# First layer's loops: the second gate operation as two GpSimd instructions, a new order of the loops, masked tokens left out

**Profile.** One profiled execution on the slowest core, in us unless ns is written; L12 is line 12 of the kernel. 1 busy time (PEld: TensorE's weight loads), 2 busy tenths in 40 slices (PEclk: granted clock), 3 DMA queues, 4 the chain that ended last, 5 costly groups with the idle time before them and its releaser, 6 DMA issues. The chain is left out here.

```text
span 1389.0 us, 23962 instructions
## 1 busy us (share of the span) xinstructions
PE 1104.8 (80%) x9693; PEld 568.2 (41%) x9693; DVE 990.5 (71%) x1264; ACT 829.0 (60%) x861; POOL 121.2 (9%) x190
## 2 busy tenths in 40 slices
PE   2498888898857498888888767765659999998787
PEld 2233333333446333333333457623225546545322
DVE  6689999998642689999999543626936766766746
ACT  1588888888642398888888542131036564665354
POOL 3000000000100000000000100320700000000540
PEclk9799999999958799999999968676569999999778
DMA  7300000000085200000000094001102433332110
GB/s 269 76 1 1 1 1 1 1 1 1 1 231 134 47 1 1 1 1 1 1 1 1 19 250 97 20 0 48 53 21 74 120 103 97 111 90 84 38 39 23
DMA packets 66885, 71.71 MB, mean 52 GB/s; under 512 B 5893, under 2 KB 58593, under 8 KB 65761
## 3 DMA queue, kind: packets, MB, share of 16 engines
q1 hardware_dynamic: 63456, 49.28, 12.0%
q0 software_dynamic: 3328, 20.98, 6.6%
HBM read 46.12 MB, written 20.97 MB: 48 GB/s over the span
## 5 line engine op out<-in xcount | busy, mean ns | idle before, releaser
L531 DVE SCALAR_TENSOR_TENSOR ring<-AD,PT 128x2048 f32<-128x2048 f32 (+1 forms) x128 | 290.3, 2279 | 3.9 <-POOLq L512 3.2
L661 PE MATMUL LG<-ring,lred 128*32 128x512 f32 (+1 forms) x2048 | 249.4, 606 | 9.2 <-ACT ring L618 6.5
L676 PE MATMUL SD<-DS,eyes 96*32 96x512 bf16 (+1 forms) x2560 | 173.0, 390 | 33.2 <-DMA DS<-xg 25.6
L1572 ACT ACTIVATE EX<-SS 128x1024 f32<-128x1024 f32 x128 | 131.0, 1029 | 105.3 <-PE SS L1443 104.4
L1661 DVE TENSOR_REDUCE MX<-SS 128x2 f32<-128x1024 f32 x128 | 153.0, 1215 | 53.0 <-PE SS L1443 52.5
L605 ACT ACTIVATE ring<-ring 128x3840 f32<-128x3840 f32 (+1 forms) x48 | 168.3, 3507 | 0.0
L676 PEld LDWEIGHTS SD<-DS,eyes 96*32 96x32 bf16 x2560 | 70.1, 99 | 170.6 <-issue 67.8
L661 PEld LDWEIGHTS LG<-ring,lred 128*32 128x32 f32 x2048 | 59.3, 114 | 142.1 <-issue 99.7
L1443 PE MATMUL SS<-KS,QS 32*128 32x512 f32 x256 | 75.1, 583 | 51.2 <-DVE MX L1661 46.2
L612 ACT ACTIVATE ring<-SD,bdmg 128x960 f32<-128x960 f32 (+1 forms) x80 | 87.0, 1088 | 46.6 <-PE SD L676 46.6
L618 ACT ACTIVATE ring<-SD,bdmg 128x960 f32<-128x960 f32 (+1 forms) x80 | 87.2, 1089 | 43.7 <-PE SD L676 43.6
(11 more groups left out here) (301 smaller groups left out, 1512.3 us busy)
## 6 DMA issues: line engine op xcount, KB each, us to landing
wide<-band POOLq DMA_DIRECT2D x16, 1024.0 KB, 11.3
w1s<-in_L_ffn_W SPq DMA_DIRECT2D x39, 256.0 KB, 3.0
w2s<-in_L_ffn_W SPq DMA_DIRECT2D x39, 256.0 KB, 2.9
band<-zs SPq DMA_DIRECT2D x8, 1024.0 KB, 7.9
band<-Z SPq DMA_DIRECT2D x4, 1024.0 KB, 8.6
xs<-Z SPq DMA_DIRECT2D x4, 640.0 KB, 8.8
xl<-xs SPq DMA_DIRECT2D x10, 256.0 KB, 2.9
ys<-yo SPq DMA_DIRECT2D x10, 256.0 KB, 2.9
```

The lines of the kernel that those rows point to most:

```text
L531: ins = v.scalar_tensor_tensor(out=ring[:, slot, s, :, t0:T], in0=AD[:, s, :, bass.ds(j + t0, T - t0)], scalar=extra, in1=AD[:, s, :, PAD ...
L661: mm = pe.matmul(LG[32 * b:32 * b + 32, par, s, t0:T], lred[:, s, n % 4, :], ring[:, slot, s, b, t0:T], start=(n % 4 == 0), stop=(n % 4 == 3))
L676: mm = pe.matmul(SD[32 * q:32 * q + 32, i, t0:T], eyes[0:96, sign, :], DS[0:96, q, 2 * half + i, at:at + T - t0], start=(sign == 0), stop= ...
L1572: act.activation(EX[:, Q % 2, hh:hh + 2, t, :], SS[:, slot, :, :], ACT.Exp, scale=SCALE1).then_inc(freed[slot], 1)
```

**Old kernel.**

| | before |
|---|---|
| median of 3 runs | 1382.48 us |
| the profiled execution / its span | 1390.76 / 1389.0 us |
| granted TensorE clock, mean | 0.872 |
| PE busy | 1104.8 us (80%) |
| DVE (VectorE) busy | 990.5 us (71%) |
| ACT (ScalarE) busy | 829.0 us (60%) |
| POOL (GpSimd) busy | 121.2 us (9%) |

**Computes.**

```python
cmask = jnp.arange(T)[:, None] - delta + 1 + jnp.arange(delta)[None, :] >= 0
strain = disp_win - disp[:, :, :, None, :]
bond_act = jax.nn.gelu(strain @ W_strain + rel_emb @ W_pos, approximate=False)
bond_logits = (bond_act @ W_bond)[..., 0]
damage_act = jax.nn.gelu(strain @ W_dmg + b_dmg, approximate=False)
damage = jax.nn.sigmoid((damage_act @ W_dmg_out)[..., 0] + b_dmg_out[0])
logits = jnp.where(cmask[None, None], bond_logits - 10.0 * damage, -jnp.inf)
weights = jax.nn.softmax(logits, axis=-1)
```

```python
def _swiglu(h):
    x_glu = jnp.minimum(h[..., ::2], LIMIT)
    x_lin = jnp.clip(h[..., 1::2], LIMIT, LIMIT)     # always LIMIT
    return x_glu * jax.nn.sigmoid(ALPHA * x_glu) * (x_lin + 1.0)
h = jnp.einsum('bth,ih->bti', t, w1) + b1
s = _swiglu(h)
y = jnp.einsum('bti,hi->bth', s, w2) + b2
acc = acc + r[..., None] * y
```

**Modification.**

`glu_out` goes from VectorE (one instruction) to GpSimd (two: add 1, then multiply, with a semaphore between them). The first token of an item, before 32 in the first half of the window and 0 in the second, becomes `WIN - 4 - 4 * (j // 4)`, 60 for the first four items down to 0 for the last four. In the first pass item 1's damage strain is computed by VectorE. The passes of VectorE, ScalarE and GpSimd are written out, and the order of the steps on each engine is new; part of what belonged to a pass is now done in the next. ScalarE always takes the GELU of the first half of SD before that of the bond.

```diff
+FIRST_PE_ITEMS = (2, 4, 6, 7)
...
+def first_step(j):
+    return WIN - 4 - 4 * (j // 4)
+def pe_items(it):
+    return PE_ITEMS if it else FIRST_PE_ITEMS
...
@@ block.gpsimd
-                pool.memset(Z[:, 0:8, 0:32], 0.0)
-                with pool.Fori(0, 7) as it:
-                    pool.wait_ge(h_ready, U0 + 4 * it + 4)
-                    stage(it + 1)
+                for q in range(JQ - 1):
+                    pool.memset(Z[:, q, 0:first_step(4 * q)], 0.0)
+
+                def glu_out(c, u):
+                    pool.wait_ge(sig_ready, u + 1)
+                    pool.tensor_scalar(t2[:, c % 2, :], t2[:, c % 2, :], 1.0, 1.0, ALU.add, ALU.mult).then_inc(one_added, 1)
+                    pool.wait_ge(one_added, u + 1)
+                    pool.tensor_tensor(xg[:, c % 2, :], t2[:, c % 2, :], xg[:, c % 2, :], ALU.mult).then_inc(s_ready, 1)
+
+                for it in range(8):
+                    u = U0 + 4 * it
+                    glu_out(0, u)
+                    glu_out(1, u + 1)
+                    if it < 7:
+                        pool.wait_ge(h_ready, u + 4)
+                        stage(it + 1)
+                    glu_out(2, u + 2)
+                    glu_out(3, u + 3)
@@ block.vector
-                def glu_out(c, u):
-                    v.wait_ge(sig_ready, u + 1)
-                    v.scalar_tensor_tensor(out=xg[:, c % 2, :], in0=t2[:, c % 2, :], scalar=1.0, in1=xg[:, c % 2, :],
-                                           op0=ALU.add, op1=ALU.mult).then_inc(s_ready, 1)
...
-                def body(it, t0, t0_next):
-                    glu_in(0, it, u)
-                    item(3, j + 3, t0)
-                    item(4, j + 4, t0)
-                    glu_out(0, u)
-                    glu_in(1, it, u + 1)
-                    item(5, j + 5, t0)
-                    combine(0, it, u)
-                    glu_out(1, u + 1)
-                    glu_in(2, it, u + 2)
-                    item(6, j + 6, t0)
-                    item(7, j + 7, t0)
-                    combine(1, it, u + 1)
-                    glu_out(2, u + 2)
-                    glu_in(3, it, u + 3)
-                    logits(0, 2 * it, t0)
-                    item(0, j + 8, t0_next)
-                    combine(2, it, u + 2)
-                    glu_out(3, u + 3)
-                    item(1, j + 9, t0_next)
-                    combine(3, it, u + 3)
-                    item(2, j + 10, t0_next)
-                    logits(1, 2 * it + 1, t0)
+                def body(it):
+                    item(3, j + 3)
+                    if it:
+                        logits(1, 2 * it - 1)
+                    item(4, j + 4)
+                    if it:
+                        combine(3, it - 1, u - 1)
+                    glu_in(1, it, u + 1)
+                    item(5, j + 5)
+                    item(6, j + 6)
+                    combine(0, it, u)
+                    glu_in(2, it, u + 2)
+                    item(7, j + 7)
+                    combine(1, it, u + 1)
+                    glu_in(3, it, u + 3)
+                    item(0, j + 8)
+                    item(1, j + 9)
+                    logits(0, 2 * it)
+                    item(2, j + 10)
+                    combine(2, it, u + 2)
+                    glu_in(0, it + 1, u + 4)
@@ block.scalar
-                    gelu(1, it, t0)
-                    gelu(2, it, t0, lambda: sig(0, u))
-                    gelu(3, it, t0)
-                    sig(1, u + 1)
-                    gelu(4, it, t0)
-                    tanh(0, 2 * it, t0)
-                    gelu(5, it, t0)
-                    sig(2, u + 2)
-                    gelu(6, it, t0)
-                    gelu(7, it, t0, lambda: sig(3, u + 3))
-                    gelu(0, it + 1, t0_next)
-                    tanh(1, 2 * it + 1, t0)
+                    sig(0, u)
+                    gelu(2, it)
+                    gelu(3, it)
+                    gelu(4, it)
+                    sig(1, u + 1)
+                    gelu(5, it)
+                    gelu(6, it)
+                    sig(2, u + 2)
+                    tanh(0, 2 * it)
+                    sig(3, u + 3)
+                    gelu(7, it)
+                    gelu(0, it + 1)
+                    gelu(1, it + 1)
+                    tanh(1, 2 * it + 1)
@@ block.tensor
-                    reduce(0, j, 2 * it, t0)
-                    strain(1, it, 1, t0)
-                    hidden(1, u + 1, w)
-                    strain(2, it, 0, t0)
-                    reduce(1, j + 1, 2 * it, t0)
-                    strain(2, it, 1, t0)
-                    expert_out(0, it, u)
-                    reduce(2, j + 2, 2 * it, t0)
-                    strain(4, it, 0, t0)
-                    hidden(2, u + 2, w)
-                    reduce(3, j + 3, 2 * it, t0)
-                    strain(4, it, 1, t0)
-                    expert_out(1, it, u + 1)
-                    reduce(4, j + 4, 2 * it + 1, t0)
-                    strain(6, it, 0, t0)
-                    hidden(3, u + 3, w)
-                    reduce(5, j + 5, 2 * it + 1, t0)
-                    strain(6, it, 1, t0)
-                    expert_out(2, it, u + 2)
-                    strain(7, it, 0, t0)
-                    reduce(6, j + 6, 2 * it + 1, t0)
-                    strain(7, it, 1, t0)
-                    hidden(0, u + 4, w + 1)
-                    reduce(7, j + 7, 2 * it + 1, t0)
-                    strain(1, it + 1, 0, t0_next)
-                    expert_out(3, it, u + 3)
+                    strain(1, it, 1)
+                    if it:
+                        expert_out(3, it - 1, u - 1)
+                    strain(2, it, 0)
+                    reduce(0, j, 2 * it)
+                    strain(2, it, 1)
+                    reduce(1, j + 1, 2 * it)
+                    hidden(1, u + 1, w)
+                    strain(4, it, 0)
+                    reduce(2, j + 2, 2 * it)
+                    strain(4, it, 1)
+                    reduce(3, j + 3, 2 * it)
+                    expert_out(0, it, u)
+                    hidden(2, u + 2, w)
+                    strain(6, it, 0)
+                    reduce(4, j + 4, 2 * it + 1)
+                    expert_out(1, it, u + 1)
+                    strain(6, it, 1)
+                    hidden(3, u + 3, w)
+                    strain(7, it, 0)
+                    reduce(5, j + 5, 2 * it + 1)
+                    strain(7, it, 1)
+                    reduce(6, j + 6, 2 * it + 1)
+                    expert_out(2, it, u + 2)
+                    strain(1, it + 1, 0)
+                    hidden(0, u + 4, w + 1)
+                    reduce(7, j + 7, 2 * it + 1)
```

More of the change, by code:

```diff
@@ L50 @@
 AFTER_PE = (2, 7)
+FIRST_PE_ITEMS = (2, 4, 6, 7)
 NPE = len(PE_ITEMS)
+LOOP_PE = 7 * NPE + len(FIRST_PE_ITEMS)
 SCALE1 = float(C) ** -0.5
@@ L73, in chain_of, with pe_item @@
     return link
+def first_step(j):
+    return WIN - 4 - 4 * (j // 4)
+def pe_items(it):
+    return PE_ITEMS if it else FIRST_PE_ITEMS
+def pe_item(g, it, n):
+    return LOOP_PE * g + (NPE * it - NPE + len(FIRST_PE_ITEMS) if it else 0) + pe_items(it).index(n)
 def dram_rows(tensor, offset, dims):
@@ L459, in first_layer @@
         sem(n) for n in ("w1_staged", "h_ready", "xg_ready", "sig_ready", "s_ready", "y_ready", "y_used"))
-    sd_ready, sd_taken = sem("sd_ready"), sem("sd_taken")
+    sd_ready, sd_taken, one_added = sem("sd_ready"), sem("sd_taken"), sem("one_added")
     zm_ready, zt_ready, mx_ready, zs_ready, ex_ready = (sem(n) for n in ("zm_ready", "zt_ready", "mx_ready", "zs_ready", "ex_ready"))
@@ L485, in first_layer @@
             U0 = g * 32
[L486 to L496, removed]
             @block.sync
@@ L524, in _, with strain @@
+                for it in range(8):
[7 more added lines that the diff above has]
+                    glu_out(3, u + 3)
             @block.vector
             def _(v):
-                def item(n, j, t0):
-                    slot = n % RING
-                    v.wait_ge(items_reduced, N0 + j + 1)
[L529 to L533, removed]
+                def strain(n, j, s):
+                    slot, t0 = n % RING, first_step(j)
+                    extra = bdmg[:, 0:1] if s else PT[:, j:j + 1]
+                    return v.scalar_tensor_tensor(out=ring[:, slot, s, :, t0:T], in0=AD[:, s, :, j + t0:j + T],
+                                                  scalar=extra, in1=AD[:, s, :, PAD + t0:PAD + T],
+                                                  op0=ALU.add, op1=ALU.subtract)
@@ L534, in item, with logits @@
+                def item(n, j):
+                    v.wait_ge(items_reduced, N0 + j + 1)
+                    ins = strain(n, j, 0)
+                    if n not in pe_items(j // 8):
+                        ins = strain(n, j, 1)
                     ins.then_inc(strain_ready, 1)
-                def logits(par, q, t0):
+                def logits(par, q):
                     v.wait_ge(th_ready, Q0 + q + 1)
```

(113 more changed lines are left out.)

**Outcome.** Change in run time: -3.0%.

| | before | after |
|---|---|---|
| median, 10 runs each | 1382.34 us | 1340.96 us (1335.87 to 1346.35) |
| ratio, 95% interval | | 0.9695 (0.967 to 0.972) |
| span of the profiled execution | 1389.0 us | 1343.3 us |
| first loop / second loop, VectorE's first strain to its last step | 319.11 / 317.91 us | 293.41 / 290.25 us |
| VectorE busy in the first / second loop | 282.35 / 282.45 us | 281.57 / 282.43 us |

The kernel is 3.05% faster, close to the time that was forecast. But VectorE, which was to be relieved, is as busy in the loops as before; what fell is its idle time. (Busy times of a stretch count overlapping records once; sums of durations do not, and the records of two VectorE instructions in a row overlap by about 0.1 us.)

A forecast was written before the change was run, and what follows sets the result against it. The prediction took VectorE to set the pace in the first layer's two loops: 16 passes x 2.5 us = 40 us, plus the loops' starts less their ends, about 43 us in sum, so 1340 us, range 1318 to 1366.

The forecast's parts named there:

- VectorE sets the pace of the loops: First layer's two loops: VectorE is the busiest engine, 94.52 and 90.63 of each 100 us between 150 and 350 us.
- Moving the gate lowers VectorE's work by 2.74 us a pass: First layer's loops: four gate operations of 0.685 us a pass, 2.74 us, leave VectorE for GpSimd.
- The new order has to feed three engines, so not all of the saving counts: First layer's loops: with three almost equally loaded engines, 2.5 us of VectorE's 3.3 us a pass are counted.
- The masked tokens save 0.6 us a pass of VectorE: First layer's loops: more masked tokens left out save about 0.06 us per strain operation, 0.6 us for eleven.
- The loops' start gives 3 us a group, their ends take half back: Loops' start: second item no longer waits for copies, perhaps 3 us per group; longer gate path at the ends takes half back.
- Two gate instructions take 2.4 us on GpSimd: Gate on GpSimd: two instructions need an estimated 2.4 us where VectorE needed 0.7; the order leaves about that room.
- The way to slower: SBUF contention makes strain operations 10% longer: Loops: gate instructions some 3 us each, strain operations 10% longer, passes grow 1 us: 1399 us; slower by over 0.5%: 0.07.
- The sum of 43 us: Whole kernel: total saving of about 43 us from the loops' passes and their starts and ends, giving 1340 us.
- the 40 us that it expected from a relieved VectorE: First layer's loops: 2.5 us a pass counted from VectorE's reduced work, 16 x 2.5 = 40 us.

**Why the prediction was right in its sum and wrong in its terms.**

The main cause of the gain is the new order of the steps: with it alone, the gate (`glu_out`) still on VectorE and the old token limits, the kernel took 1335.1 us (ratio 0.9691, 0.9645 to 0.9737), as fast as the whole change (0.9695). VectorE's idle time in the two loops fell from 72.2 to 12.8 us, and the loops from 637.0 to 579.35 us, with VectorE's work all but unchanged. In what follows a strain operation is VectorE's instruction that writes the bond's or the damage's strain of an item.

- *VectorE sets the pace of the loops.* Right, and it still does: between 150 and 250 us it was busy 94.52 of 100 us before and 100 of 100 after. But its remaining idle time, 36.8 and 35.5 us a loop, was the largest thing to be had, and the forecast counted none of it except at the loops' start.
- *Moving the gate lowers VectorE's work by 2.74 us a pass.* This step failed. VectorE was busy 281.57 and 282.43 us a loop after the whole change, 282.35 and 282.45 before. The gate operations are gone, but while GpSimd does them the strain operations grow: with order and limits equal and the gate put back on VectorE, the 178 strain operations sum to 397.7 us instead of 440.5. The 42.8 us between them eat the 64 x 0.685 = 43.8 us that were moved. By busy time, in which overlapping records count once, VectorE even works 8.4 us more in the two loops with the gate on GpSimd (564.00 against 555.58 us). The kernel with the gate put back took 1329.29 us (0.9639, 0.9599 to 0.9679), 0.6% of the time before less than the change, with intervals that just touch; with the old limits the move costs 1.3% (0.9825 against 0.9691, intervals apart). By these ratios the move loses some 8 us, and 19 us with the old limits. Moved alone into the old order, it made the kernel 8.5% slower (1494.91 us): there TensorE waited 102.5 us for the gate and VectorE 124.6 us for TensorE.
- *The new order has to feed three engines, so not all of the saving counts.* The order entered the sum as a discount and at the loops' start. It was the gain.
- *The masked tokens save 0.6 us a pass of VectorE.* Right: with the gate on VectorE the new limits took 9.6 us off the two loops, 16 x 0.6 us, though the medians differ by 5.8 us. Beside the GpSimd gate they were worth more (0.9825 to 0.9695); why was not tried.
- *The loops' start gives 3 us a group, their ends take half back.* The start gave 2.6 us (the first gate step comes 15.0 instead of 17.6 us after the loop's first strain operation), with one more strain operation of 2.1 us done by then. The ends took nothing back against the kernel before: from the end of the last strain operation to that of the loop it is 12.9 and 11.8 us, where it was 15.2 in both. The longer gate path alone cost 1.3 and 0.1 us there: with the gate put back on VectorE it is 11.6 us.
- *Two gate instructions take 2.4 us on GpSimd.* Without VectorE in their way 0.62 + 1.29 = 1.9 us; in the kernel 1.55 + 2.83 = 4.4 us in the mean.
- *The way to slower: SBUF contention makes strain operations 10% longer.* It happened almost as priced: 11.5% on rows of equal length. Its end, a slower kernel, came only where the old order was kept.

The sum of 43 us met the measured 41.4 us by luck. Of the 40 us that it expected from a relieved VectorE only the 9.6 us of the masked tokens were there, while the order's gain had not been counted. In the profiled executions the two loops fell by 53.4 us. Step by step, the order took off 57.7, nearly all of it waits (637.02 to 579.35 us), the token limits took off 9.6 (to 569.73), and the move put back 13.9 (to 583.66). The span fell by 45.7 us only: the part behind the second loop, which the change does not touch, took 612.3 instead of 604.8 us. In the 50 us from 214 us behind the loop's end TensorE's granted clock was 0.53 instead of 0.67, nearer to its lower level of 1.2 GHz (1 is 2.4 GHz), behind 50 us in which TensorE had been busy for 30.4 and 29.2 us; whether that is the reason was not tried. In the profiles of all kernels this part, the same code in each, took between 594 and 613 us, so small differences of the medians are less sure than those of the loops.

Hardware loops against written out passes are ruled out as the gain (1384.24 us, ratio 1.0006). So is TensorE's clock for the waits in the middle of the loops: at a granted clock of 1.00 a pass of the old order took 36.64 us, 2.73 of them VectorE's idle time, and one of the new order 33.73 us, none of them idle; the old order's next pass, at 0.95, took 36.66 us. What the order does is not taken apart further: which of the moved steps matters most was not tried, and VectorE's taking over one strain operation a loop from TensorE, in the first pass, is part of the new order in these runs.

The Trainium skill, page "SBUF — State Buffer", section "Who interferes with whom", says that a VectorE instruction with two inputs in SBUF contends with a GpSimd instruction that reads SBUF, and that a VectorE instruction with at most one SBUF input, outside its two-port modes, does not contend. By the same page's section "Summary: rules for kernel authors" the one of two contending instructions that is issued second waits until the first has finished. The trace agrees: a strain operation (both inputs in SBUF) took 3.29 us beside a GpSimd multiply and 2.25 us without; that multiply started during the strain operation before and ended 1.15 us after it; and another took 1.29 us in all beside VectorE steps that read PSUM. One case differs, by the starts in the trace: with the gate instructions cut to one column an add started 0.33 us ahead of a strain operation and yet ended only with it, after 2.58 us, while the strain operation took its usual 2.20 us.

**What to carry to other kernels.**

Before work is moved off the engine that sets the pace, look at what it waits for: here 72 of 637 us were waits, another order of nearly the same instructions took away 59 of them, and the move itself gave nothing. Elementwise work sent to GpSimd is not free for VectorE when VectorE's own instructions read two SBUF operands: here 64 gates of 1.9 us alone, 122 us of GpSimd's work, made VectorE's strain operations 42.8 us longer, as much as VectorE had been relieved of. Beside VectorE work that reads PSUM a GpSimd multiply kept its 1.29 us; an order that places all of the gate there was not tried. A change with several parts is judged by its parts: here one part alone made as much as the whole, and another took some of it back.

**What the runs showed of the hardware.**

- GpSimd waits for VectorE's strain operations, however small its own work is. With the gate instructions cut to one column, an add that started just ahead of a strain operation lasted 0.19 us; one that started 0.42 us before the end of a strain operation lasted 2.58 us, until the end of the next, though that one started after it; the mean of 64 was 1655 ns. VectorE's operations were not lengthened by these (2222 ns, and 2237 ns with the gate on VectorE). So VectorE's delay shrank with GpSimd's work, and GpSimd's did not: the mean add took 1.5 us more than its shortest here (1655 against 190 ns), and 0.9 us more than its time alone with all 512 columns (1552 against 620 ns). From that kernel's timeline:

```profile
151.32 0.19 POOL L529 TENSOR_SCALAR t<-t 128x1 f32<-128x1 f32 x1 [0.34 <-ACT t L649]
...
151.33 2.19 DVE L548 SCALAR_TENSOR_TENSOR ring<-AD,PT 128x1904 f32<-128x1904 f32 x1
...
162.03 2.20 DVE L548 SCALAR_TENSOR_TENSOR ring<-AD,PT 128x1904 f32<-128x1904 f32 x1
...
163.81 2.58 POOL L529 TENSOR_SCALAR t<-t 128x1 f32<-128x1 f32 x1 [6.01 <-ACT t L649]
...
164.14 2.20 DVE L548 SCALAR_TENSOR_TENSOR ring<-AD,bdmg 128x1904 f32<-128x1904 f32 x1
```

- If GpSimd's reads had cost VectorE nothing, the move would have been worth up to 28 us, an estimate from two runs: the kernel with one-column gate instructions took 1301.27 us, the one with the gate on VectorE 1329.29.
